# Prologue merged into one block with two load queues, one loop turn in place of two, and three reordered seams in a two-layer recurrent and attention kernel

**Trace summary.** The page is one execution under the profiler, slowest core; times in us unless marked ns, Lnnn a source line. Parts: engine busy times, 40 slices in busy tenths (PEclk is TensorE's granted clock), DMA queues, the critical chain, the costliest instruction groups (busy, mean ns, idle before and its releaser), DMA issues. The chain is left out here.

```text
span 3519.0 us, 89054 instructions
## 1 busy us (share of the span) xinstructions
PE 3365.3 (96%) x34556; PEld 2272.8 (65%) x34556; DVE 2584.2 (73%) x6183; ACT 1868.9 (53%) x4135; POOL 1286.4 (37%) x1473
## 2 busy tenths in 40 slices
PE   3999999999999999999989999999999999999998
PEld 2666666666667666666656666666666666766666
DVE  4777877778677776777767777787777867777677
ACT  2365463645636465464654636556364563646546
POOL 3523335242343423425234252333524234342342
PEclk9999999999999999999999999999999999999999
DMA  3101010010100101101010010101001010010100
GB/s 91 26 23 49 11 46 21 20 48 12 48 18 23 45 23 37 23 25 38 23 38 22 26 37 23 49 11 50 18 20 48 13 47 18 23 45 23 37 23 26
DMA packets 98492, 109.71 MB, mean 31 GB/s; under 512 B 21152, under 2 KB 75024, under 8 KB 98064
## 3 DMA queue, kind: packets, MB, share of 16 engines
q1 hardware_dynamic: 98064, 103.94, 11.3%
HBM read 74.01 MB, written 17.30 MB: 26 GB/s over the span
## 5 line engine op out<-in xcount | busy, mean ns | idle before, releaser
L847 POOL TENSOR_TENSOR qx<-qx 128x512 f32<-128x512 f32 x256 | 278.2, 1091 | 685.0 <-ACT qx L1093 684.1
L1223 DVE TENSOR_TENSOR am<-bank,causal 128x512 f32<-128x512 f32 x512 | 328.2, 683 | 42.2 <-PE bank L1597 42.2
L1448 DVE TENSOR_TENSOR sq_lo<-qx,sq_hi 128x512 fp32r<-128x512 f32 x256 | 207.8, 812 | 193.3 <-ACT sq_hi L1072 192.8
L1356 DVE TENSOR_REDUCE row_max<-bank 128x4 f32<-128x384 f32 x512 | 271.9, 549 | 91.9 <-PE bank L1755 91.9
L968 ACT ACTIVATE tanh_g<-bank 128x256 f32<-128x256 f32 x128 | 49.2, 384 | 405.7 <-PE bank L1486 405.7
L1486 PE MATMUL bank<-w_vg,xt 128*128 128x512 f32 x512 | 252.3, 615 | 0.0
L1527 PE MATMUL bank<-xt,w_down 128*128 128x512 f32 x512 | 237.2, 596 | 0.0
L1871 PE MATMUL bank<-sq_hi,pj_t 128*128 128x512 f32 x512 | 214.4, 419 | 16.4 <-DVE sq_lo L1448 9.8
L1365 DVE TENSOR_TENSOR am<-bank,row_max 128x384 f32<-128x384 f32 x384 | 212.8, 554 | 9.8
L1093 ACT ACTIVATE qx<-bank,scale_fc 128x512 f32<-128x512 f32 x256 | 177.7, 694 | 56.2 <-PE bank L1858 56.2
L1012 ACT ACTIVATE am<-am 128x384 f32<-128x384 f32 x384 | 200.2, 526 | 9.8 <-DVE am L1365 3.3
(11 more groups left out here) (261 smaller groups left out, 8740.0 us busy)
## 6 DMA issues: line engine op xcount, KB each, us to landing
g_wide<-gate_rows SPq DMA_DIRECT2D x64, 512.0 KB, 6.4
qt<-in_L_attn_x SPq DMA_DIRECT2D x136, 128.0 KB, 2.2
x<-in_L_attn_x SPq DMA_DIRECT2D x128, 128.0 KB, 2.2
out<-x SPq DMA_DIRECT2D x128, 128.0 KB, 1.7
k<-k SPq DMA_DIRECT2D x96, 128.0 KB, 2.4
x<-in_L_ffn_w_fc SPq DMA_DIRECT2D x1, 1024.0 KB, 5.8
attn<-in_L_ffn_w_proj SPq DMA_DIRECT2D x1, 1024.0 KB, 8.2
w_up<-in_L_ffn_Wu SPq DMA_DIRECT2D x1, 512.0 KB, 6.0
```

The lines of the kernel that those rows point to most:

```text
L847: nc.gpsimd.tensor_tensor(sq[:, n % 3, :], relu[:, n % 3, :], relu[:, n % 3, :], ALU.mult)\
L1223: nc.vector.tensor_tensor(am_tiles[:, :, j], bank[3 + j][:].rearrange("p (f e t) -> p f e t", f=2, e=2), causal[:].unsqueeze(1).unsqueeze( ...
L1356: nc.vector.tensor_reduce(row_max[:, j, :], bank[1 + j][:, 0:4 * KW].rearrange("p (h k) -> p h k", k=KW), AX.X, ALU.max, negate=(j == 0)). ...
L1448: nc.vector.tensor_tensor(sq_lo[:, n % 3, :], sq[:, n % 3, :], sq_hi[:, n % 3, :].bitcast(F32), ALU.subtract)\
```

**Timings so far.**

| what | value |
| --- | --- |
| time, median of 3 | 3522.17 us |
| profiled execution, its own time | 3520.74 us |
| its span | 3519.0 us |
| PE busy | 3365.3 us (96%) |
| DVE busy | 2584.2 us (73%) |
| ACT busy | 1868.9 us (53%) |
| POOL busy | 1286.4 us (37%) |
| granted TensorE clock, mean | 0.996 |
| PE busy in the sequence from 295.20 to 511.00 us | 210.89 of 215.80 us |

**Task.**

```python
x = L0_attn_x                                   # [16, 1024, 256]
xn = layernorm(x)
s = gated_linear_attention(xn)                  # q, k, v; log-sigmoid decays from a rank-16 projection;
                                                # state = state*exp(gk/16) + v k^T over 1024 steps, 16 heads of 16;
                                                # layer norm with gamma, beta; times silu(xn @ Wg); @ Wout
g = silu(top2_of_8_experts(xn))                 # relu(x @ Wd + bd) @ Wu + bu, softmax of the two largest logits
x = x + s * g
xn = layernorm(x)
s = window_attention(xn)                        # 16 query heads, 2 key/value heads, window of 64; @ Wo + bo
h = bitlinear(xn, w_fc) + gate * (xn @ v.T @ fast_b.T @ u.T)
g = silu(bitlinear(relu(h) ** 2, w_proj))       # hidden 1024; weights made ternary with a scale for each row
out = x + s * g
```

**Modification.** The prologue's three blocks become one. The weight loads are split: those needed first, and the first sequence's input, are issued by ScalarE, the rest by SyncE. On VectorE the first sequence's statistics come ahead of the ternary weights, its normalisation between them, and the low-rank split between the two ternary matrices; TensorE and ScalarE follow that order with banks given by hand. GpSimd makes the constants in another order. The loop unrolls 16 sequences in place of 8, so that it has one turn. In the second attention the bias sum stands behind the last difference of a chunk, not ahead of the last maximum; the values' turn moves from bank 0 to bank 7 and the turned window values of all parts but the first from bank 7 to bank 0, with the waits that this needs; the first exponentials stand ahead of the queries' copies. The first decay sum stands behind the seventh queries-and-keys projection. The sum of variance and epsilon moves from GpSimd to VectorE, and the second half of the next head's rstd comes after the eighth square, not the sixth.

The diff, with the semaphore counts, further lists of loads, the constants of GpSimd and removed blocks of the prologue (shown above) left out:

```diff
--- before.py
+++ after.py
@@ -42,8 +42,8 @@
 MT = HID // P
 EPS = 1e-5
 BIG = -1e30
+UNROLL = 16
 DV = 2 * DH
-UNROLL = 8
...
@@ -211,7 +211,8 @@
     gk_nat = am_flat[:, 4 * D + 3 * P:5 * D + 3 * P]
     b_nat = am_flat[:, 3 * D + 3 * P:4 * D + 3 * P]
     cum_mid, first_half, second_half = (am_flat[:, 3 * D + i * P:3 * D + (i + 1) * P] for i in range(3))
-    fc_nat, fc_ter, pj_ter = x, xn, kt
+    fc_nat, pj_ter = x, kt
+    fc_ter = qx_flat[:, 0:MT * D].rearrange("p (m d) -> p m d", d=D)
     pj_nat = attn2[:].rearrange("p c d -> p (c d)").rearrange("p (o h) -> p o h", o=KD)
...
+        (ffn_gate[:], a["L1_ffn_gate"].partition_broadcast(P)),
+        (w_kv2[:, :, 0, :], a["L1_attn_Wk"].rearrange("(k p) n -> p k n", p=P)),
+        (w_kv2[:, :, 1, :], a["L1_attn_Wv"].rearrange("(k p) n -> p k n", p=P)),
+    ]
     for r in range(4):
         first = 32 * r
-        loads += [
+        first_loads += [
             (w_zl[:, :, first:first + RANK], a["L0_attn_Wgk1"].rearrange("(k p) n -> p k n", p=P)),
             (w_zl[:, :, first + RANK:first + RANK + E], a["L0_ffn_w_gate"].rearrange("(k p) n -> p k n", p=P)),
             (gk_nat[first:first + RANK, :], a["L0_attn_Wgk2"]),
         ]
-    loads += [
-        (w_kv2[:, :, 0, :], a["L1_attn_Wk"].rearrange("(k p) n -> p k n", p=P)),
-        (w_kv2[:, :, 1, :], a["L1_attn_Wv"].rearrange("(k p) n -> p k n", p=P)),
-        (bc_o2[:], a["L1_attn_bo"].partition_broadcast(P)),
-        (v_nat[:], a["L1_ffn_v"]),
-        (fb_t[:], a["L1_ffn_fast_b"].rearrange("j i -> i j")),
-        (ffn_gate[:], a["L1_ffn_gate"].partition_broadcast(P)),
+    first_loads += [
+        (w_q[:], a["L0_attn_Wq"].rearrange("(k p) n -> p k n", p=P)),
+        (bc_gk[:], a["L0_attn_bgk2"].partition_broadcast(P)),
     ]
+    loads.append((bc_o2[:], a["L1_attn_bo"].partition_broadcast(P)))
     nat_loads = [
         (fc_nat[:], a["L1_ffn_w_fc"].rearrange("(m p) d -> p m d", p=P)),
         (pj_nat, a["L1_ffn_w_proj"].rearrange("(o p) h -> p o h", p=P)),
...
@@ -352,13 +357,12 @@
         dve.wait_ge(s["nst_ok"], at("nst_ok", NC))
         for c in range(NC):
             nc.vector.bn_aggr(moments[:, c, :], stats[:, c, :]).then_inc(s["nst_ok"], 1)
+        dve.wait_ge(s["nst_ok"], at("nst_ok", 2 * NC))
+        nc.vector.tensor_scalar(veps[:], moments[:, :, 1], EPS, None, ALU.add).then_inc(s["nve_ok"], 1)
 
     def head_rstd(pool, part):
 
-        if part == 0:
-            pool.wait_ge(s["nst_ok"], at("nst_ok", 2 * NC))
-            nc.gpsimd.tensor_scalar(veps[:], moments[:, :, 1], EPS, None, ALU.add).then_inc(s["nve_ok"], 1)
-            pool.wait_ge(s["nve_ok"], at("nve_ok", 1))
+        pool.wait_ge(s["nve_ok"], at("nve_ok", 1))
         some = slice(part * NC // 2, (part + 1) * NC // 2)
         nc.gpsimd.tensor_tensor(rstd[:, some], veps[:, some], minus_half[:, some], ALU.pow).then_inc(s["nrs_ok"], 1)
 
@@ -476,6 +480,17 @@
 
     with nc.Block() as block:
 
+        @block.sync
+        def _(sp):
+            for dst, src in nat_loads:
+                sp.dma_start(dst, src).then_inc(nat_sem, 16)
+            sp.wait_ge(prep, 4)
+            for r in range(4):
+                sp.dma_start(b_nat[32 * r:32 * r + E, :], a["L0_ffn_bu"]).then_inc(b_sem, 16)
+            for dst, src in loads:
+                sp.dma_start(dst, src).then_inc(w_sem, 16)
+            sp.wait_ge(w_sem, 16 * len(loads))
+
         @block.gpsimd
         def _(pool):
             done = [0]
...
-                rows = slice(b * WB, (b + 1) * WB)
-                for part in range(4):
-                    link(nc.gpsimd.tensor_copy(four_bf[rows, part * WB:(part + 1) * WB], ident[rows, rows]))
+            nc.gpsimd.memset(o_veps[:], 0.0).then_inc(cleared, 1)
+            pool.wait_ge(cleared, 2)
+            for part in range(2):
+                head_rstd(pool, part)
             link(nc.gpsimd.affine_select(out=causal[:], in_=causal[:], compare_op=ALU.is_ge, fill=0.0, base=0,
                                          pattern=[[1, P]], channel_multiplier=-1))
...
+            nc.gpsimd.memset(expert_no[:, 0:1], 0.0).then_inc(cst_done, 1)
+            for t in (band_q, vt, state, v2):
+                link(nc.gpsimd.memset(t[:], 0.0))
+            for t in (head_block, head_mask):
...
-            dve.wait_ge(nat_sem, 16 * len(nat_loads))
-            dve.wait_ge(cleared, 1)
-            for nat, ter, scale, n, width in ((fc_nat[:], fc_ter, scale_fc, MT, D), (pj_nat, pj_ter, scale_pj, KD, HID)):
+            def scales(nat, scale, n, width):
 
                 link(nc.vector.tensor_reduce(scale[:], nat, AX.X, ALU.add, apply_absolute_value=True))
                 link(nc.vector.tensor_scalar(scale[:], scale[:], 1.0 / width, 1e-5, ALU.mult, ALU.max))
                 link(nc.vector.tensor_scalar(thr[:, 0, 0:n], scale[:], 0.5, None, ALU.mult))
                 link(nc.vector.tensor_scalar(thr[:, 1, 0:n], scale[:], -0.5, None, ALU.mult))
-                for m in range(n):
-                    link(nc.vector.tensor_scalar(ter[:, m, :], nat[:, m, :], thr[:, 1, m:m + 1], None, ALU.is_lt))
-                    link(nc.vector.scalar_tensor_tensor(ter[:, m, :], nat[:, m, :], thr[:, 0, m:m + 1],
-                                                        ter[:, m, :], ALU.is_gt, ALU.subtract))
+
+            def ternary(nat, ter, m):
+
+                link(nc.vector.tensor_scalar(ter[:, m, :], nat[:, m, :], thr[:, 1, m:m + 1], None, ALU.is_lt))
+                link(nc.vector.scalar_tensor_tensor(ter[:, m, :], nat[:, m, :], thr[:, 0, m:m + 1],
+                                                    ter[:, m, :], ALU.is_gt, ALU.subtract))
+
+            for c in range(NC):
+                head_stats(dve, c)
+            head_moments(dve)
+            dve.wait_ge(nat_sem, 16 * len(nat_loads))
+            dve.wait_ge(cleared, 2)
+            scales(fc_nat[:], scale_fc, MT, D)
+            for m in range(2):
+                ternary(fc_nat, fc_ter, m)
+            for c in range(NC):
+                head_normalise(dve, c)
+            for m in range(2, MT):
+                ternary(fc_nat, fc_ter, m)
             link(nc.vector.reciprocal(rscale[:], scale_fc[:]))
             link(nc.vector.tensor_tensor(u_nat[:], u_nat[:], rscale[:].unsqueeze(2).broadcast_to([P, MT, RANK]),
                                          ALU.mult))
@@ -571,6 +612,19 @@
                 link(nc.vector.tensor_copy(u_st[:, :, hi:hi + RANK], u_hi[:].bitcast(F32)))
                 link(nc.vector.tensor_copy(u_st[:, :, lo:lo + RANK], u_lo[:]))
 
+            scales(pj_nat, scale_pj, KD, HID)
+            dve.wait_ge(first_sem, 16 * len(first_loads))
+            link(nc.vector.tensor_copy(gk_st[:, 0:D], gk_nat))
+            for r in (1, 3):
+                rows = slice(32 * r, 32 * r + 32)
+                link(nc.vector.tensor_tensor(gk_st[rows, 0:D], gk_nat[rows, :], gk_st[rows, 0:D].bitcast(F32),
+                                             ALU.subtract))
+            dve.wait_ge(cst_done, 1)
+            link(nc.vector.tensor_copy(gk_st[:, D:D + E], pick[:]))
+            for g in range(NG):
+                head_low_split(dve, g)
+            for m in range(KD):
+                ternary(pj_nat, pj_ter, m)
             dve.wait_ge(b_sem, 16 * 4)
             link(nc.vector.tensor_copy(b_up[:], b_nat))
             for r in (1, 3):
@@ -579,128 +633,97 @@
...
-                                             ALU.subtract))
             for k in range(KD):
                 for first_col in rank_hi + rank_lo:
-                    nc.vector.tensor_scalar(w_low[:, k, first_col:first_col + RANK], bank[2 + k][:, 0:RANK],
+                    nc.vector.tensor_scalar(w_low[:, k, first_col:first_col + RANK], bank[2][:, k * RANK:(k + 1) * RANK],
                                             ffn_gate[:], None, ALU.mult)
                 for g in range(2):
...
         def _(pe):
+            n = 0
+
+            def turn(turned, parts):
+
+                nonlocal n
+                for j, part in enumerate(parts):
+                    mm = nc.tensor.transpose(turned[:, j * P:(j + 1) * P], part, ident[:])
+                mm.then_inc(tern_pe, 1)
+                n += 1
+
+            pe.wait_ge(cleared, 2)
             for p in range(NC // 2):
                 head_turn(pe, p, "before")
+            pe.wait_ge(tern, 4 + 2 * MT)
+            for k in range(KD):
+                for m in range(0, MT, 4):
+                    turn(bank[n][:], [fc_ter[:, m + j, k * P:(k + 1) * P] for j in range(4)])
+            pe.wait_ge(first_sem, 16 * len(first_loads))
             for g in range(NG):
+                pe.wait_ge(tern_act, g + 1)
                 head_low(pe, g, "before")
-            for p in range(NC // 2):
-                head_project(pe, p, "before")
+            pe.wait_ge(tern_act, 3)
+            for k in range(KD):
+                mm = nc.tensor.matmul(bank[2][:, k * RANK:(k + 1) * RANK], v_nat[:, k * P:(k + 1) * P], fb_t[:], start=True,
```

(152 more changed lines are left out.)

30 lines of the change are left out of this document (11 added, 19 removed).

**Predicted.** TensorE was taken to bound the loop, but nothing ahead of it. The terms for prologue, turn and sequences summed as 3522 - 30 - 10 - 19 = 3463 us, range 3446 to 3483.

**After the run.** Faster: a run takes 1.8% less time than it did.

The changed kernel took 3459.32 us (median of 4 runs, 3458.46 to 3460.7) against 3521.89 us: a ratio of 0.9824, 95% interval 0.981 to 0.9839, 62.6 us less. The forecast was 3463.

A forecast was written before the change was run, and what follows sets the result against it.

The forecast's parts named there:

- the sequences: All 16 sequences of the loop: second attention and seams together gain 1.2 us a sequence, -19 us in all.
- Prologue: Ahead of the loop: with loads on two queues and the head interleaved, VectorE's chain decides; start near 50 us, -30 us.
- Turn: At the loop's second turn: TensorE's one wait of 10.5 us goes with 16 copies unrolled, -10 us.
- Second attention: Bias sum behind the last difference: four chunks gain about 0.3 us each, two lose about 0.3; net -0.5 us a sequence.
- First decay seam: First cumulation's 13.9 us wait: keys ahead fill it, but later decays may hold the scores; half counted, -0.4 us a sequence.
- Norm and perceptron: Perceptron and shorter norm chain, where the projection waits 9.8 us in all for squares: -0.3 us a sequence.
- The strongest way to the other side: In each sequence: new waits cost 2.5 us or more, +42 us, giving 3524 us; chance of slower 0.02.

**Why the prediction was right, and which of its terms were off.**

The changed kernel is 62.6 us faster because of three things: 24.0 us ahead of the loop, where the stages of the prologue now overlap, 12.2 us at the one turn that it no longer takes, and 23.8 us in the 16 sequences, where TensorE waits less, in the second attention above all (by the traces, 60.0 us of span). The forecast of 3463 us had -30, -10 and -19. The measured 3459.3 lies in its range, but that it lies within 4 us of the forecast is in part luck: the prologue was counted 6 us too high, the turn 2 and the sequences 5 too low.

**Prologue: right in mechanism, too large by 6 us.** The forecast was that the stages, put one behind another by blocks and by one wait for every load, would overlap in one block until VectorE's chain decides. They do: TensorE's first matmul no longer waits 43.0 us for the last load, VectorE is busy 38.05 of 56.10 us, and the loop starts at 56.2 us, not 80.2. The second queue has no part in this: with every load back on SyncE's queue the kernel took 3459.43 us, the same. The Trainium skill says so in "DMA: Bandwidth & Descriptors", "Rules for kernel authors": spreading DMAs over issuing engines saves only issue time, as all share the same DMA engines. The trace agrees: 9.3 us of later issue cost nothing. What is left to explain the gain is the single block, the order on the engines and the smaller groups of loads; no run separated these three. The forecast started VectorE's chain at about 10 us, had it work 36.2 us without a pause, to about 46, and ended the tail 4 us after it, for a start at 50. In the trace VectorE's ternary work begins at 14.11 us, since the first sequence's statistics stand ahead of it and their input, loaded beside two megabytes of weights, takes 7.6 us to land. VectorE waits 8.1 us for it, and is idle for 3.6 us more behind 14.11. Its last work ahead of the loop ends at 50.9 us, and 5.3 us pass before the first matmul of the loop.

The changed kernel's wait for the first sequence's input, and its timeline of the prologue's two ends:

```profile
DVE stats L354 <- DMA qt<-in_L_attn_x: 8.1, 4, 3.2
...
12.88 0.43 DVE L354 BATCH_NORM_STATS2 stats<-qt 128x6 f32<-128x256 f32 x1 [0.45 <-DMA qt<-in_L_attn_x]
...
14.11 2.29 DVE L583 TENSOR_REDUCE scale_fc<-x 128x8 f32<-128x2048 f32 x1
...
50.74 0.16 DVE L479 FIND_INDEX8 top_i<-top,logits 128x8 uint32<-128x8 f32 x1
...
52.17 2.19 ACT L457 ACTIVATE xn<-am 128x512 f32<-128x512 f32 x4
...
56.18 5.85 PE L1529 MATMUL bank<-xt,w_k 128*128 128x512 f32 x8 [4.53 <-PEq L732]
```

The last absolute values on ScalarE end at 54.36 us and the block's end and barrier take 1.8 us more; the forecast's 4 us had no room for the barrier.

**Turn: right, short by 2 us.** The forecast took the wait of 10.5 us alone. With four turns in place of one the kernel took 3497.78 us, 12.8 us more for each of the three, of which 11.1 is the wait and about 1.7 what the matmuls behind it lose at a granted clock of 0.53. The forecast's term left out the clock. The Trainium skill, "TensorE: Matmul & The Clock Gate", "What's actually happening", has TensorE drop to 1.2 GHz when idle and come back to 2.4 GHz under work; the windows of the turn agree with both: 0.53 after the empty stretch, 1.00 a few us later.

**Second attention: right for the bias sum, and its largest part not seen.** The forecast was a gain of 0.3 us in four chunks and a loss of 0.3 in two, net -0.5 a sequence (by these terms, -0.6). With the bias sum alone put back ahead of a chunk's last maximum the kernel took 3465.32 us, 6.0 more: +0.37 a sequence, made of +1.07 in four stretches (0.34, 0.33, 0.31, 0.09) and -0.70 in two. But with the whole seam undone (the bias sum, the banks, the first exponentials and the first window values' copy) it took 3475.57 us, 16.3 more. The 0.65 us a sequence between them lie in the first chunk, where the first exponentials now stand ahead of a query's copy on ScalarE: TensorE had waited there for ScalarE's copies of the turned probabilities, 9.2 us in 16 sequences. That wait is gone in the changed kernel and back with the seam undone. The exponentials' place was not tried alone; an estimate from the traces gives it some 0.4 of the 0.65 us, and the rest only together with the later copy of the window values, which had held VectorE 0.86 us ahead of the differences that the exponentials need. The forecast had no term for it, though the wait stood in the trace of the kernel before.

**First decay seam: the doubt was right, the size near.** The forecast counted half of the 13.9 us, because the decays come later when the keys' projection goes first. They do: the wait ahead of the decay sum goes and 12.1 us appear ahead of the scores, since ScalarE does the keys' copy and a table load of 1.28 us between the sum and the first decay. The seam gains 0.29 us a sequence, 0.4 was forecast. With the decays put ahead of the copy on ScalarE the kernel took 3452.13 us, 7.2 less, and none of the 12.1 us were left. The Trainium skill, "ScalarE: Activation LUTs", "What ACT_TABLE_LOAD costs", gives 1283 ns for the load; the trace agrees with its 1.28 us. That page of the Trainium skill adds a drain of about 1380 ns; here the copy ended at 287.58 us and the decay began at 288.89 us, 1.31 us for the whole switch, and the measurement decides.

**Norm and perceptron: -0.3 a sequence forecast, -0.16 found.** The perceptron gives 0.47 us, but the second norm's sum of epsilon, now on VectorE for every chunk, makes the state matmul of three chunks wait, and the recurrent chunks lose 0.31. With that sum back on GpSimd and the next head's second rstd (the power -1/2 of its variances) back after the sixth square, the kernel took 3461.45 us, 2.1 more, within what can be told apart; in its trace the recurrent chunks are 0.32 us shorter and the perceptron 0.32 us longer, so the rstd's place gives 0.32 of the 0.47 us. That the sum moves onto the busier engine was not priced. The wait that the forecast named, the projection's for the squares, did not shrink: 9.8 us before, 10.3 after. What shrank is idle time of the weight loads ahead of it, 12.6 us before and 3.8 after.

The strongest way to the other side, new waits that cost 2.5 us or more a sequence (the forecast's 42 us for them is 2.6 in each of 16), did not come: the new waits that the trace shows add up to 27.1 us (12.1 + 9.1 + 5.9), 1.7 a sequence, and more than that was freed.

**What to carry to other kernels.**

Price a reordering at its seam in both directions: the wait that it removes, and the next instruction of every engine that now comes later. Where a function needs a table load of ScalarE, put it so that the load falls into a wait: with the decays first the load ran from 286.25 to 287.53 us, while the decay behind it waited for its sum until 287.96, and that was worth 7.2 us. In a prologue, look for the one wait that covers every load, here 43.0 us long; it went when the loads came in smaller groups in order of need, each with its semaphore, though these were not tried alone. A second queue added nothing here, where the chain of another engine was longer. An empty stretch on TensorE costs its length and what the slow matmuls behind it lose, here 11.1 and 1.7 us.

**What was not expected of the hardware.**

The start of a loop's turn cost TensorE about the same with both lengths of the body: 10.5 us once with 8 sequences unrolled, 11.1 us on average with 4, and about 1.7 us more in the matmuls behind it, the first of which ran at about half clock. A switch of ScalarE's table cost 1.31 us from the end of the copy to the start of the exponential.
